# A mixture of experts in a graph layer: rows scattered into sorted order, or tokens found by one-hot matmuls and gathered tile by tile

## The chip, the core and the metric

The kernel runs on one core of a Trainium2 chip. The metric is the device time of one execution in microseconds; lower is better. A core has five engines that run their own instruction streams and meet at semaphores: TensorE (PE; its weight loads are listed as PEld), VectorE (DVE), ScalarE (ACT), GpSimd (POOL) and SyncE (SP), which here only issues DMAs. DMAs move data between the core's memory (SBUF) and device memory; TensorE writes to PSUM.

## The reference, cut to what matters

Two graph layers run over 2500 nodes of 256 numbers and 40000 edges. Each has a graph part with attention and then a mixture of experts. The change rewrites the mixture of the first layer, which computes for the normalised rows `tokens`:

```python
logits = tokens @ router_w.T                      # 8 experts
probs = softmax(logits); rw, re = top_k(probs, 2); rw = rw / max(rw.sum(-1), 1e-12)
combine = zeros((N, E)).at[arange(N)[:, None], re].set(rw)
out = tokens
for e in range(E):
    h = gelu(tokens @ w1[e] + b1[e])              # 256 x 256
    y = h @ w2[e] + b2[e]                         # 256 x 256
    out = out + combine[:, e:e + 1] * y
```

So each token goes to two experts of eight. The result is added to `x`.

## The kernel before

The program is a chain of blocks; each block gives every engine its instructions and ends with a barrier of all engines. In order: loads; first layer norm; sums over neighbours (`neighbour_sums`, in which SP also fills two blank tables in device memory); `linear_attention`; `sage_and_mix`; a layer norm; `mixture`; then the second layer with its edge messages, attention and a mixture of one expert.

`state` holds a row of 515 numbers for each node: x, the normalised row xn, a one, a share and a number; a tile is 125 nodes, and there are 20 tiles. `xn_T` holds the normalised rows turned.

`mixture` (L1316 to L1562) works like this. TensorE makes the logits with the tokens as stationary and 8 router columns as moving operand, 20 tiles times two halves of 128 (L1459). Meanwhile POOL adds xn to x in 20 additions (L1403), and VectorE writes the node numbers into `state` (L1516). `Gate` (L1156) takes the softmax and the two best experts on VectorE. `Dispatch` (L1215) counts the tokens of each expert by two matmuls with a lower triangle and with ones, and gives each token and choice a slot in a table sorted by expert, in which an expert's part begins at a multiple of 125 rows; `way.slot` is that slot, `way.owner` the expert of each tile of the table.

Then POOL scatters the rows (259 numbers: xn, one, share, number) into the table in device memory, 20 tiles for the first choice and, after VectorE has added 2500 to all numbers, 20 tiles for the second (L1408). SP waits for all of them (L1381) and loads the table back in groups of four tiles (`load_rows`, L48, two DMAs each). While the scatters run, VectorE and SP work out which sets of edges each node tile needs (`EdgeLanes`, here `lanes`: L1099 to L1153), which only the second layer uses.

The tile loop goes over 48 tiles of 125 rows. TensorE turns four tiles at a time (L1428), multiplies by w1 with the weights as stationary operand (L1441, the result is hidden by tokens), and by w2 with the hidden values as stationary operand (L1451). VectorE copies the owner's w1 and its bias into a ring of three (L1512), adds b2 (L1550) and takes the row numbers out of the loaded rows (L1544), for which it first waits until the answers of the group before last are written (L1543). ScalarE copies the turned rows (L1484) and does the gelu with its bias (L1494). POOL scatters the answers by row number, and blank rows are out of bounds and dropped (L1415). At the end SP loads the answers by node (L1392), and VectorE adds them with their shares (L1559).

The diff's other places: `Blanks` (L140), whose `choice_rows` is the blank table of this mixture, and `linear_attention` (L731), where VectorE normalises and POOL applies gain and shift tile by tile, before TensorE's sums and three short products close the block.

## Time and profile before

| | us |
|---|---|
| median of 3 runs (1887.09 to 1891.33) | 1887.75 |
| the profiled execution: its own time | 1888.61 |
| the profiled execution: its span in the trace | 1886.8 |

| engine | busy us | share of the span | instructions |
|---|---|---|---|
| PE (matmul) | 1417.6 | 75% | 7482 |
| PEld (weight load) | 973.7 | 52% | 7482 |
| DVE | 802.1 | 43% | 2407 |
| ACT | 472.7 | 25% | 929 |
| POOL | 607.4 | 32% | 702 |

The mean granted TensorE clock of that execution is 0.865 of full speed. Times in the profile count from the start of the span; the execution's own time is 1.8 us longer than the span. A share of busy time is an average over stages with different limits, so what a stage is worth is read from its own stretch. An instruction of POOL that issues an indirect DMA is counted as busy while POOL makes that DMA; the transfer itself follows.

### The profile page before, as it was taken

To read this page: it belongs to the slowest core of one execution; us is meant where nothing else is said; L and a number is where in the kernel's file an instruction comes from. 1 tells how busy PE (TensorE), PEld (TensorE's weight loads), DVE (VectorE), ACT (ScalarE), POOL (GpSimd) and SP (SyncE) were. 2 spreads that over 40 slices of the span, in tenths; PEclk is the share of its full clock that TensorE was granted. 3 is DMA by queue.
4 is the path that set the end of the run, shared out by engine and by line. 5 is a ranking of instruction groups with operands and counts; after the bars stand their busy time and mean duration, and the time that the engine had idled before them with its cause. 6 is when DMAs were issued, how large, how long until landed. Compare 5 with 4: busy or idle time off the path is not lost. (4 is left out here: it accounts for less than half of the span.)

```text
span 1886.8 us, 22463 instructions
## 1 busy us (share of the span) xinstructions
PE 1417.6 (75%) x7482; PEld 973.7 (52%) x7482; DVE 802.1 (43%) x2407; ACT 472.7 (25%) x929; POOL 607.4 (32%) x702
## 2 busy tenths in 40 slices
PE   1999999756850388157888988998778699159998
PEld 1566669323650277045665665676446433036655
DVE  4699991484672033532322322223488700201101
ACT  1355551111210133011222222222341232012121
POOL 0111100076037455106665665665203000401112
PEclk9999999875855699577898988898888899679999
DMA  3830000300033343544545555554100250322120
GB/s 70 177 116 2 2 2 2 80 1 9 0 122 76 81 104 95 111 130 152 178 161 173 178 178 175 169 188 129 35 1 1 49 175 0 82 71 62 37 58 10
DMA packets 94398, 162.30 MB, mean 86 GB/s; under 512 B 25697, under 2 KB 67126, under 8 KB 89037
## 3 DMA queue, kind: packets, MB, share of 16 engines
q1 hardware_dynamic: 59927, 101.55, 18.7%
q0 software_dynamic: 34352, 59.22, 10.8%
q8 instruction: 68, 1.11, 0.3%
q14 instruction: 51, 0.42, 0.1%
HBM read 126.57 MB, written 36.05 MB: 86 GB/s over the span
## 5 line engine op out<-in xcount | busy, mean ns | idle before, releaser
L1676 PE MATMUL em_projected<-em_w,em_attr 128*128 128x256 f32 x1252 | 337.4, 418 | 81.0 <-issue 64.6
L1662 POOL DMA_INDIRECT em_gathered<-edge_table,el_which x313 | 297.7, 951 | 170.8 <-DVE em_hidden L1747 91.1
L1676 PEld LDWEIGHTS em_projected<-em_w,em_attr 128*128 128x128 f32 x1252 | 257.6, 209 | 158.6 <-issue 120.0
L1747 DVE TENSOR_TENSOR em_hidden<-em_projected,em_gathered 128x512 f32<-128x512 f32 (+1 forms) x157 | 104.3, 687 | 256.4 <-DMA el_firsts<-el_found_dram 115.2
L2282 PE MATMUL oe_up<-xn_T,oe_w 128*128 128x500 f32 x384 | 167.9, 596 | 9.9 <-DMA oe_b<-in_ffn_b_T 6.2
L418 DVE TENSOR_SCALAR nm_hot_key<-nm_key_order,nm_key_now 125x500 bf16<-125x500 int16 x500 | 174.2, 348 | 0.0
L1767 ACT ACTIVATE em_hidden<-em_hidden 128x512 f32<-128x512 f32 (+1 forms) x157 | 97.4, 629 | 297.7 <-DVE em_hidden L1747 243.5
L462 PE MATMUL nm_acc<-nm_hot_key,nm_hot_a 125*125 125x500 bf16 x500 | 161.4, 399 | 0.4
L417 DVE TENSOR_SCALAR nm_hot_a<-nm_order,nm_key_now 125x125 bf16<-125x125 int16 x500 | 128.5, 257 | 0.0
L2282 PEld LDWEIGHTS oe_up<-xn_T,oe_w 128*128 128x128 f32 x384 | 74.0, 194 | 97.9 <-issue 89.2
L2358 ACT ACTIVATE oe_hidden<-oe_up,oe_b 128x500 f32<-128x500 f32 x96 | 64.9, 677 | 178.2 <-PE oe_up L2282 178.1
L462 PEld LDWEIGHTS nm_acc<-nm_hot_key,nm_hot_a 125*125 125x125 bf16 x500 | 61.4, 134 | 78.0 <-DVE nm_hot_key L418 69.0
L2321 PE MATMUL oe_down<-oe_wd,oe_hidden 128*125 x448 | 97.9, 379 | 0.9 <-ACT oe_hidden L2358 0.9
L2267 POOL DMA_INDIRECT out<-xn_T,oe_number x28 | 33.4, 1194 | 194.8 <-DVE xn_T L2406 135.6
L1428 PE MATMUL mx_turned<-ident,mx_rows 125*128 125x125 f32 x96 | 15.9, 292 | 101.1 <-DMA mx_rows<-choice_rows 86.1
L2403 DVE TENSOR_TENSOR xn_T<-oe_down,oe_bd 125x256 f32<-125x256 f32 x28 | 11.9, 425 | 186.1 <-PE oe_down L2321 186.1
L2321 PEld LDWEIGHTS oe_down<-oe_wd,oe_hidden 128*125 128x125 f32 x448 | 83.6, 188 | 13.8 <-issue 1.7
L405 POOL TENSOR_TENSOR nm_key_now<-ek_keys,ek_window_base 125x10 f32<-125x10 f32 x100 | 27.8, 278 | 195.1 <-DVE nm_hot_key L418 187.9
L535 ACT ACTIVATE nm_adj_T<-nm_acc 125x500 f16<-125x500 f32 x100 | 60.6, 606 | 87.7 <-PE nm_acc L462 87.7
L1415 POOL DMA_INDIRECT mx_answers<-mx_result,mx_number x48 | 57.8, 1205 | 71.5 <-DVE mx_result L1550 57.4
L217 PE MATMUL ln_turned<-ident,state 125*128 125x125 f32 x160 | 27.8, 346 | 57.9 <-DVE state L205 57.9
L1428 PEld LDWEIGHTS mx_turned<-ident,mx_rows 125*128 125x128 f32 x96 | 11.9, 151 | 106.7 <-DMA mx_rows<-choice_rows 86.5
(386 smaller groups left out, 2347.5 us busy)
## 6 DMA issues: line engine op xcount, KB each, us to landing
em_attr<-in_edge_attr_sets SPq DMA_DIRECT2D x39, 1024.0 KB
oe_wd<-in_ffn_Wd SPq DMA_DIRECT2D x8, 1024.0 KB, 11.5
best_rows<-blank SPq DMA_DIRECT2D x1, 7041.0 KB
choice_rows<-blank SPq DMA_DIRECT2D x1, 6070.3 KB
mx_rows<-choice_rows SPq DMA_DIRECT2D x12, 453.2 KB
em_gathered<-edge_table,el_which POOLq DMA_INDIRECT x313
state<-in_x SPq DMA_DIRECT2D x2, 2240.0 KB
mx_answer<-mx_answers SPq DMA_DIRECT2D x10, 448.0 KB
```

Of the source, the lines that this page charges most:

```text
L417: nc.vector.tensor_scalar(hot_a[:, n % RING, :], order[:], key_now[:, w_ % KEY_RING, s, 1:2], None, ALU.is_equal)
L418: nc.vector.tensor_scalar(hot_key[:, n % RING, :], key_order[:].rearrange("p b d -> p (b d)"), key_now[:, w_ % KEY_RING, s, 0:1], None, AL ...
L462: nc.tensor.matmul(acc[:, w_ % 2, 0:KEYS], hot_a[:, n % RING, :], hot_key[:, n % RING, :], start=(s == 0), stop=(s == SPAN - 1)).then_inc( ...
L535: nc.scalar.activation(adj_T[:, t % 2, :, j * WINDOW:(j + 1) * WINDOW], acc[:, w_ % 2, 0:KEYS].rearrange("p (b d) -> p b d", b=TILES), ACT ...
L1415: nc.gpsimd.indirect_dma_start(out=answers, out_offset=bass.IndirectOffsetOnAxis(ap=number[:, (i // QUAD) % 2, i % QUAD:i % QUAD + 1].bitc ...
L1662: nc.gpsimd.indirect_dma_start(out=gathered[:, n % GATHERED, :], out_offset=None, in_=table, in_offset=bass.IndirectOffsetOnAxis(ap=lanes. ...
L1676: last = nc.tensor.matmul(projected[:, k % BANKS, n % 2, :], blocks[:, n % SET_BLOCKS, f, :], w1[:, f, :], start=(f == 0), stop=(f == KB - 1))
L1747: nc.vector.tensor_tensor(pair_slots(k), projected[:, k % BANKS, 0:width, :], gathered[:, at:at + width, :], ALU.add).then_inc(pre_ready, 1)
L1767: nc.scalar.activation(pair_slots(k), pair_slots(k), ACT.Relu).then_inc(hidden_ready, 1)
L2282: last = nc.tensor.matmul(up[:, i % 2, 0:CHUNK], w1[:, k, m * 128:(m + 1) * 128], columns[:, k, :], start=(k == 0), stop=(k == KB - 1))
L2321: last = nc.tensor.matmul(down[:, i % 2, 0:DIM], hidden[:, n % 2, m, j * P:(j + 1) * P], wd[:, bass.ds(experts[j] * (HB * DIM) + m * DIM, ...
L2358: nc.scalar.activation(hidden[:, n % 2, m, :], up[:, i % 2, 0:CHUNK], ACT.Gelu, bias=b1[:, m:m + 1]).then_inc(hidden_ready, 1)
```

## The change

The mixture no longer has a sorted table of rows in device memory. The normalised rows are stored there in node order (`xn_rows`). A new helper `Origins` finds, for each row of each sorted tile, which token stands in it: the slot of a token and choice is split into tile (slot >> 7) and row (slot & 127), both are written as one-hot vectors, and 40 matmuls sum the token's place in the node tile plus one and its node tile into a table of 128 rows by tiles (`found`). Sorted tiles have 128 rows, so there are at most 47. POOL gathers each tile's rows from `xn_rows` by node, six tiles ahead, and scatters its answers, in one order.

In the loop the tokens, turned, are the stationary operand of both products, and the weights are the moving one, read at the owner's place; so w1 is not copied, hidden values come out as tokens by hidden, VectorE adds b1 (loaded to all partitions) before ScalarE's gelu, and the hidden values are turned by TensorE and copied by VectorE before the second product. The router's 8 columns, padded to 32, are stationary, and 500 tokens are moving; four chunks write to four lanes of 32 partitions. ScalarE copies the logits and TensorE turns them. The lanes of the edges move to `linear_attention`. The biases b1 and b2 come as one broadcast each.

```diff
@@ Blanks @@
-        self.choice_rows = p.nc.dram_tensor("choice_rows", [self.many * P, ROW - DIM], F32).ap()
-        for rows, parts, columns in ((self.choice_rows, 120, slice(DIM, ROW)), (self.best_rows, 100, slice(0, ROW))):
...
@@ linear_attention @@
+        lanes.enter(p, scope)
                 load_rows(sp, x[:], A["x"].rearrange("(t p) d -> p t d", p=P), reloaded)
+                lanes.sync_first(sp)
+                lanes.sync_last(sp)
                 sp.wait_ge(loaded, 6 * 16)
...
                     normalise(g)
+                lanes.vector_steps(dve)
+                lanes.vector_last(dve)
             @block.gpsimd
             def _(pool):
+                lanes.pool_steps(pool)
...
@@ new: Origins @@
+    def vector_first(self, dve):
+        dve.wait_ge(self.made, 1)
+        nc.vector.tensor_copy(self.row_order[:], self.row_order_i[:])
+        nc.vector.tensor_copy(self.tile_order[:], self.tile_order_i[:])
+        nc.vector.tensor_copy(self.part[:], self.part_i[:])
+        nc.vector.tensor_copy(self.source[:], self.source_i[:])
+
+    def vector_steps(self, dve, slots):
+        nc, chain, n = self.nc, self.chain, self.top * TILES
+        nc.vector.tensor_scalar(self.tile_i[:], slots, 7, None, ALU.arith_shift_right)
+        chain.tick(nc.vector.tensor_scalar(self.row_i[:], slots, 127, None, ALU.bitwise_and))
...
+        nc.vector.tensor_tensor(self.hot_tile[:], self.tile_order[:].unsqueeze(1).broadcast_to([P, n, self.tiles]),
+                                self.tile[:].unsqueeze(2).broadcast_to([P, n, self.tiles]), ALU.is_equal).then_inc(self.tiles_hot, 1)
+        dve.wait_ge(self.tiles_hot, 1)
+        nc.vector.tensor_tensor(self.values[:, 1], self.hot_tile[:], self.source[:].unsqueeze(2).broadcast_to([P, n, self.tiles]),
+                                ALU.mult).then_inc(self.parted, 1)
+        for q in range(4 * self.top):
+            mine = slice(q * 5, (q + 1) * 5)
+            nc.vector.tensor_tensor(self.hot_row[:, mine], self.row_order[:].unsqueeze(1).broadcast_to([P, 5, 128]),
+                                    self.row[:, mine].unsqueeze(2).broadcast_to([P, 5, 128]), ALU.is_equal).then_inc(self.rows_hot, 1)
...
+    def tensor_steps(self, pe, found):
+        pe.wait_ge(self.parted, 2)
+        for j in range(n):
+            if j % 5 == 0:
+                pe.wait_ge(self.rows_hot, j // 5 + 1)
+            last = nc.tensor.matmul(found, self.hot_row[:, j, :], self.values[:, :, j, :], start=(j == 0), stop=(j == n - 1))
...
@@ mixture, SP @@
-                sp.dma_start(router[:], by_block(A["router_T"])).then_inc(router_loaded, 16)
+                sp.wait_ge(cleared, 1)
+                sp.dma_start(router[:, :, 0:EXPERTS], by_block(A["router_T"])).then_inc(router_loaded, 16)
+                load_rows(sp, xn_rows.rearrange("(t p) d -> p t d", p=P), xn[:, :, 0:DIM], stored)
...
@@ mixture, POOL @@
-                for n in range(TOP):
-                    pool.wait_ge(rows_numbered, n + 1)
-                    for t in range(TILES):
-                        nc.gpsimd.indirect_dma_start(out=sorted_rows, ...)
+                pool.wait_ge(stored, 32)
+                pool.wait_ge(origin.ready, 1)
+                for i in range(TILED + RING):
+                    if i < TILED:
+                        if i >= RING:
+                            pool.wait_ge(turn_ready, i - RING + 1)
+                        nc.gpsimd.indirect_dma_start(
+                            out=rows[:, i % RING, :], out_offset=None, in_=xn_rows, in_offset=bass.IndirectOffsetOnAxis(
+                                ap=origin.node[:, i:i + 1].bitcast(mybir.dt.uint32), axis=0)).then_inc(got[i % RING], 16)
+                    j = i - RING
+                    if j >= 0:
+                        pool.wait_ge(result_ready, j + 1)
+                        nc.gpsimd.indirect_dma_start(out=answers, ...).then_inc(written[j % RESULTS], 16)
...
@@ mixture, TensorE @@
-                for t in range(TILES):
-                    for k in range(KB):
-                        last = nc.tensor.matmul(logits[:, t, :], xn_T[:, k, t * P:(t + 1) * P], router[:, k, :],
+                for first, last_chunk in ((0, 4), (4, CHUNKS)):
+                    for k in range(KB):
+                        for q in range(first, last_chunk):
+                            lane = q % 4 * LANE
+                            last = nc.tensor.matmul(banks[lane:lane + LANE, 4 + q % 4, 0:CHUNK] if q < 4 else banks[0:LANE, 3, 0:CHUNK],
+                                                    router[:, k, :], xn_T[:, k, q * CHUNK:(q + 1) * CHUNK], ...)
...
+                for i in range(-3, TILED):
+                    if i + 3 < TILED:
+                        turn(i + 3)
+                    if 0 <= i + 2 < TILED:
+                        experts[(i + 2) % 3] = owner(pe, i + 2)
+                        raise_up(i + 2, experts[(i + 2) % 3])
+                    if 0 <= i + 1 < TILED:
+                        turn_back(i + 1)
+                    if i >= 0:
+                        bring_down(i, experts[i % 3])
...
@@ mixture, VectorE @@
-                lanes.vector_steps(dve)
...
+                nc.vector.memset(router[:], 0.0).then_inc(cleared, 1)
+                origin.vector_first(dve)
+                gate.vector_steps(dve, logits, logits_ready, CHUNKS)
                 way.vector_steps(dve, gate)
+                origin.vector_steps(dve, way.slots[:])
...
+                origin.vector_last(dve, found)
```

## Rows read from the trace of the kernel before

**Rows 1.** Busy time by stretch of the mixture, with TensorE's clock and the DMA share

```profile
core 0: us, PE busy (x) PEld busy (x) DVE busy (x) ACT busy (x) POOL busy (x), PEclk, DMA share, GB/s
528.70:546.90 18.20, 16.37 (x80) 16.27 (x80) 13.66 (x3) 1.28 (x1) 14.95 (x30) 0.57 0.87 260
546.90:567.80 20.90, 2.47 (x8) 2.09 (x8) 16.42 (x60) 0.34 (x1) 0.01 (x1) 0.50 0.12 49
567.80:637.30 69.50, 0.00 (x0) 0.00 (x0) 8.64 (x40) 0.00 (x0) 48.41 (x40) 0.50 0.31 77
637.30:764.90 127.60, 101.06 (x672) 89.83 (x672) 41.84 (x106) 45.21 (x121) 57.85 (x48) 0.94 0.35 91
764.90:796.00 31.10, 0.00 (x0) 0.00 (x0) 17.72 (x40) 0.00 (x0) 0.00 (x0) 0.50 0.74 165
```

**Rows 2.** Timeline of the router's stretch: start, us, engine, line, operation, idle before

```profile
530.09 13.69 POOL L1403 TENSOR_TENSOR state<-state 125x256 f32<-125x256 f32 x20
530.30 13.52 DVE L1516 CAST state<-mx_node_i 125x20 f32<-125x20 int32 x1
530.50 16.37 PE L1459 MATMUL mx_logits<-mx_router,xn_T 128*125 128x8 f32 x80 [2.52 <-DMA mx_router<-in_router_T]
...
543.73 0.16 DVE L1192 CAST mg_order<-mg_order_i 125x8 f32<-125x8 int32 x1
...
546.90 0.32 DVE L1195 COPY mg_raw<-mx_logits 125x160 f32<-125x160 f32 x1 [3.02 <-PE mx_logits L1459]
```

**Rows 3.** Timeline from the last slot to the first result

```profile
567.79 1.39 POOL L1408 DMA_INDIRECT choice_rows<-state,md_slot  x1 [24.01 <-DVEq L1313]
...
637.33 0.32 SPq L52 DMA_DIRECT2D mx_rows<-choice_rows  x1
642.07 1.09 PE L1428 MATMUL mx_turned<-ident,mx_rows 125*128 125x125 f32 x4 [86.14 <-DMA mx_rows<-choice_rows]
651.53 0.42 DVE L1550 TENSOR_TENSOR mx_result<-mx_down,mx_b 125x256 f32<-125x256 f32 x1 [8.94 <-PE mx_down L1451]
```

**Rows 4.** Groups of instructions from 525 to 795: count, busy us, mean ns, idle before

```profile
L1415 POOL DMA_INDIRECT mx_answers<-mx_result,mx_number x48 | 57.8, 1205 | 71.5 <-DVE mx_result L1550 57.4 <-issue 9.6 <-DVE mx_number L1544 4.5
...
L1408 POOL DMA_INDIRECT choice_rows<-state,md_slot x40 | 48.4, 1210 | 42.0 <-DVEq L1313 24.0 <-issue 14.9 <-DVE state L1530 3.1
...
L1550 DVE TENSOR_TENSOR mx_result<-mx_down,mx_b 125x256 f32<-125x256 f32 x48 | 20.4, 425 | 56.7 <-PE mx_down L1451 52.0 <-issue 4.7
```

**Rows 5.** Timeline of a group's start in the loop and of the loop's end

```profile
677.70 0.62 PE L1428 MATMUL mx_turned<-ident,mx_rows 125*128 125x125 f32 x4 [1.61 <-issue]
...
762.39 1.19 POOL L1415 DMA_INDIRECT mx_answers<-mx_result,mx_number  x1 [0.30 <-issue]
764.87 0.31 SPq L52 DMA_DIRECT2D mx_answer<-mx_answers  x1
```

**Rows 6.** Timeline of the edge stage's start and of the projection before it

```profile
822.33 14.08 PE L1600 MATMUL nf_projected<-em_w,xn_T 128*125 128x256 f32 x64 [0.35 <-DVE nf_rows L1609]
...
849.22 0.43 DVE L1737 TENSOR_TENSOR em_hot<-em_order,el_place 128x256 f32<-128x256 f32 x1
852.10 0.95 POOL L1662 DMA_INDIRECT em_gathered<-edge_table,el_which  x1 [0.30 <-issue]
853.75 0.69 DVE L1747 TENSOR_TENSOR em_hidden<-em_projected,em_gathered 128x512 f32<-128x512 f32 x1 [4.11 <-DMA em_gathered<-edge_table,el_which]
...
866.05 1.07 PE L1690 MATMUL em_lane_sum<-em_hidden,em_hot 128*32 128x256 f32 x16
```

**Rows 7.** Timeline of the edge lanes, first reduction and last load

```profile
568.62 0.68 DVE L1102 TENSOR_REDUCE el_low<-el_by_lane 80x2 f32<-80x512 int32 x1
...
587.92 0.21 SPq L1089 DMA_DIRECT2D el_firsts<-el_found_dram  x1
```

**Rows 8.** Timeline of the end of the linear attention

```profile
429.62 5.09 DVE L832 TENSOR_TENSOR la_kv<-la_kv,la_std 125x512 f32<-125x512 f32 x3
...
454.95 0.60 ACT L876 ACTIVATE mixer<-la_product 128x512 f32<-128x512 f32 x1 [3.87 <-PE la_product L802]
```

More of the change, by code:

```diff
@@ L1215, with __init__ @@
 class Dispatch:
-    def __init__(self, p, c, scope, name, top):
-        self.nc, self.c, self.top = p.nc, c, top
-        self.tiles = (top * NODES + EXPERTS * (P - 1)) // P
+    def __init__(self, p, c, scope, name, top, rows=P, before=None, number=None):
+        self.nc, self.c, self.top, self.rows = p.nc, c, top, rows
+        self.tiles = (top * NODES + EXPERTS * (rows - 1)) // rows
         sb = lambda n, shape, dtype=F32: p.sb(f"{name}_{n}", shape, dtype, scope)
@@ L1335, in mixture @@
-        w1 = sb("w1", [128, EXPERTS * W1])
+        router = sb("router", [128, KB, LANE])
+        logits_T = sb("logits_T", [EXPERTS, NODES])
+        w1 = sb("w1", [128, EXPERTS * KB * DIM])
         w2 = sb("w2", [128, EXPERTS * KB * DIM])
-        b2 = sb("b2", [P, EXPERTS * DIM])
-        w1_now = [sb(f"w1_now{u}", [128, W1]) for u in range(AHEAD + 1)]
-        rows = sb("rows", [P, 2, QUAD, SENT])
-        rows_T = sb("rows_T", [128, 2, KB, CHUNK])
-        hidden = sb("hidden", [128, 2, KB, P])
@@ new lines, in mixture @@
+        rows = sb("rows", [128, RING, DIM])
+        rows_T = sb("rows_T", [128, 2, KB * 128])
+        hidden = sb("hidden", [128, 2, DIM])
+        hidden_T = sb("hidden_T", [128, 2, KB * 128])
+        result = sb("result", [128, RESULTS, DIM])
+        answer = [xn[:, :, 0:DIM], sb("answer", [P, TILES, DIM])[:]]
+        cleared, router_loaded, w_loaded, stored = sem("cleared"), sem("router_loaded"), sem("w_loaded"), sem("stored")
+        routed, logits_kept, logits_ready, based = sem("routed"), sem("logits_kept"), sem("logits_ready"), sem("based")
@@ L1378, in _ @@
[L1378 to L1387 removed]
+                    mine = slice(e * KB * DIM, (e + 1) * KB * DIM)
@@ L1411, in _ @@
-                for i in range(SORTED):
-                    pool.wait_ge(number_ready, i // QUAD + 1)
-                    pool.wait_ge(result_ready, i + 1)
-                    nc.gpsimd.indirect_dma_start(out=answers, out_offset=bass.IndirectOffsetOnAxis(
-                        ap=number[:, (i // QUAD) % 2, i % QUAD:i % QUAD + 1].bitcast(mybir.dt.uint32), axis=0),
-                        in_=result[:, i % RESULTS, :], in_offset=None, bounds_check=TOP * NODES - 1,
-                        oob_is_err=False).then_inc(written[i % RESULTS], 16)
+                pool.wait_ge(stored, 32)
@@ L1444, in raise_up, with turn_back @@
                     last.then_inc(up_ready, 1)
-                def bring_down(i, expert):
+                def turn_back(i):
                     pe.wait_ge(hidden_ready, i + 1)
                     if i >= 2:
+                        pe.wait_ge(back_kept, i - 1)
+                    for k in range(KB):
+                        last = nc.tensor.transpose(back[:, i % 2, k * 128:(k + 1) * 128], hidden[:, i % 2, k * 128:(k + 1) * 128], c.ident[:])
+                    last.then_inc(back_ready, 1)
@@ L1449, in bring_down @@
+                def bring_down(i, expert):
+                    pe.wait_ge(back_kept, i + 1)
+                    if i >= 2:
                         pe.wait_ge(result_ready, i - 1)
-                    for m in range(KB):
-                        last = nc.tensor.matmul(down[:, i % 2, 0:DIM], hidden[:, i % 2, m, :],
-                                                w2[:, bass.ds(expert * (KB * DIM) + m * DIM, DIM)], start=(m == 0),
-                                                stop=(m == KB - 1))
+                    for k in range(KB):
+                        last = nc.tensor.matmul(down[:, i % 2, 0:DIM], hidden_T[:, i % 2, k * 128:(k + 1) * 128],
+                                                w2[:, bass.ds(expert * (KB * DIM) + k * DIM, DIM)], start=(k == 0), stop=(k == KB - 1))
@@ L1461, in _ @@
+                for q in range(CHUNKS):
+                    pe.wait_ge(logits_kept, q + 1)
+                    for t in range(q * 4, (q + 1) * 4):
+                        last = nc.tensor.transpose(logits[:, t, :], logits_T[:, t * P:(t + 1) * P], c.ident[:EXPERTS, :EXPERTS])
                     last.then_inc(logits_ready, 1)
                 way.tensor_steps(pe, gate)
-                pe.wait_ge(way.ready, 1)
+                origin.tensor_steps(pe, found)
+                pe.wait_ge(origin.ready, 1)
```

300 lines of the change are left out of this document (154 added, 146 removed).

## The prediction

> **What bounds the kernel now.** Read the table of busy time by stage first, because the page's shares average over stages with different limits. In [rows 1] the mixture shows as five stretches. From 528.7 to 546.9 TensorE runs the router; from 546.9 to 567.8 VectorE alone works (16.4 of 20.9 us); from 567.8 to 637.3 TensorE and ScalarE do nothing and POOL is busy 48.4 of 69.5 us, with DMA at 31%; from 637.3 to 764.9 TensorE is busy 101 of 127.6 us; from 764.9 to 796.0 the answers come back. So this block's 267 us are a chain of stages with one engine each, and the stage of 69.5 us is bound by neither arithmetic nor bandwidth. The timeline tells by what: two sets of 20 scatters issued by POOL [rows 3]. The first sits at 567.79, the row loads that wait for the last at 637.33, and the first transpose at 642.07. By the groups of lines [rows 4] one such issue takes 1210 ns; the next starts 0.30 us behind it, so 20 need 30 us and two rounds 60; the rest are waits for them to land.
>
> **The change, part by part.** The sum is made against the profiled execution: span 1886.8 us, its own time 1888.61 us, against a median of 1887.75 us in the runs shown, so 0.9 us above the median.
>
> *Router.* It needs 80 matmul instructions of 0.36 us at the low clock now, from 530.50 to 546.87, and VectorE reads the logits at 546.90 [rows 2]. The change streams 500 columns per instruction: 16 for four chunks in four lanes and 4 for the fifth. The nearest row of lanes is the edge sum, 16 instructions of 256 columns in 1.07 us [rows 6]: 0.067 us each at 2.4 GHz, so 0.26 us for 500 columns at 1.2 GHz. That gives 4.2 us, plus 4 x 0.83 for the fifth chunk, plus copies and 20 small transposes of some 4 us: logits at about 542 (541 to 545) with the router's load 0.2 us later for the wait on the memset. But that isn't what ends last. POOL's 20 additions start at 530.09 and keep VectorE's cast of 20 columns waiting for 13.52 us, to 543.82 [rows 2]. The change leaves these additions in place and puts four more casts of that kind on VectorE ahead of the gate. I take it that they wait too: 543.8 plus five casts of 0.16 is 544.6, so the router gives 2.3 us and not 5. If no cast waited, the gate's first operations on two SBUF tensors still would.
>
> *Gate and dispatch* are the same instructions: 20.9 us from 546.90 to POOL's start at 567.79 [rows 2, 3]. They end at 565.5.
>
> *Finding the tokens (added).* VectorE runs four small operations (0.8 us with their waits), one-hots of 40 x 47 = 1880 elements, their product with the source, and 8 one-hots of 640 elements. The nearest row is the edge stage's one-hot, 256 elements in 0.43 us [rows 6], of which some 0.16 is fixed (the cast of 8 numbers in [rows 2] takes that): 1.04 ns an element. So 2.1 + 2.1 + 8 x 0.8 = 10.6 us. Were two-byte operands twice as fast, it would be 5.5; no row has them with a repeated operand, so I take the full price and keep the other end. ScalarE's share runs beside. The 40 matmuls of 94 columns follow the one-hots, and the last five end about 1 us after them, while the gate's five share operations run; then six operations of 0.2. Together 13.5 us: the first gather starts at T0 = 579.0. In the same time SP writes 2.56 MB of rows and loads 6.3 MB of weights and biases; at the 260 GB/s of that stretch [rows 1] this is 34 us, done near 565. Uncovered, it would cost its excess over 579.
>
> *The scatter (removed)* stood between 567.79 and 642.07. In its place the first gather takes 0.95 us, and its rows can be used 1.9 us later: in the edge stage the gather before that of 852.10 ended 0.30 us ahead of it, at 851.80, and VectorE's sum that waited for it began at 853.75 [rows 6]: the first transpose is at 581.9.
>
> *The tile loop.* Before, 48 tiles took from 642.07 to 763.58 [rows 3, 5]. TensorE stood 1.61 us at each group start [rows 5]. Now POOL issues a gather and a scatter for each of 47 tiles in one order. A gather of 128 rows: 0.95 + 0.30 us. For a scatter of 128 rows there is no row, only scatters of 125 (1.205, [rows 4]) and gathers of 128. Its bounds are 0.95 and 1.21; I take 0.95, since both scatters of 125 rows cost the same whatever they carry (1036 or 1024 bytes a row), so that the count of rows looks to be the price, not direction or bytes. The period is 2.50 us (2.75 at the other end). The Trainium skill, page "DMA: Bandwidth & Descriptors", section "Why a DMA increments its semaphore by 16 and not by 1", says that a DMA is dealt to the largest number of engines up to 16 that divides its slowest dimension, so 5 for 125 rows and 16 for 128; by that the sum would be the one I take, and by direction 9.6 us more. No trace here shows which.
>
> TensorE's step per tile: four transposes at 0.155 (0.62 for four) and two products of 4 instructions of 0.22 (64 in 14.08, [rows 6]): 2.38 us, just below POOL's 2.50. VectorE adds two sums of 0.425 [rows 4] and a copy, 1.3 us, and ScalarE two passes of about 0.4. The copy of w1 and the loads of row groups vanish; a register load per tile and engine comes in their place, beside other work as long as POOL is the bound.
>
> Start: first transpose to the end of the first result took 9.9 us (642.07 to 651.95, [rows 3]); scatter 0 is then at 581.9 + 9.9 = 591.8. From there 40 periods: 691.8 at scatter 40. Tail: gather 46 started 1.25 before that, lands at 693.4; four steps and the last result's chain take about 7.4, the scatter 0.95, its landing 1.3 (as 763.58 to 764.87, [rows 5]): answers are loaded at 703.1. Before, that was 764.87: a gain of 61.8 us. The answer stage of 31 us [rows 1] is the same.
>
> *The lane ranges* move to linear attention. In the mixture they were hidden under the scatters: 568.62 to the last load's issue at 587.92 [rows 7], plus 2.5 for landing and 0.6 for three operations, 22.4 us. There they start when VectorE is free at 434.71, which gives 457.1; that block ends at 455.55 now [rows 8]. POOL's additions there hold their casts back, and the casts hold POOL's last products back by about 1 us, while SP's round trips are shorter in a quiet queue. I add 1.6 us (0 to 5).
>
> *The fill of one blank table* vanishes beside the neighbours' sums, whose engines wait for no such DMA: nothing.
>
> Sum: -61.8 + 1.6 = -60.2; 1888.6 - 60.2 = 1828.4, or 1827.6 from the median. I say 1828.5.
>
> **Rivals.**
> A. Scatters stay at 1.21 us although they have 128 rows: 40 x 0.25 = 10 more, 1838. For it: all scatters of the trace cost this and no gather does.
> B. TensorE becomes the bound: register loads fall between transposes and product, as the 1.61 us at the group starts are made of four of them. 2.38 + 0.4 = 2.8, or 2.9 with a wait: 40 x 0.3 to 0.4 = 12 to 16 more, 1842. Against it: TensorE's sequencer can run ahead if the rows are there.
> C. The lanes don't run side by side: 20 x 0.83 = 16.6, logits at 552, gate 7.4 later: 1836. Against it: the edge sum's row.
> D. Slower than before: POOL's order makes a ring. Scatter j stands ahead of gather j+7 and waits for a result that needs gather j+3. That costs nothing while gather to result stays under three periods and an issue (8.75 us; by the rows 0.95 + 1.9 + 2.4 + 0.9 = 6.2). From 13.3 us the period is 4.0, 40 periods cost 60 more and the gain is gone; at 15 us (4.6) the time is 1912. It needs landings of over 9 us; the trace shows 1.9 for gathers.
> E. VectorE locks POOL out: in [rows 2] one of the two keeps the other waiting. If each of the three operations per tile stopped POOL for its 0.42 us, the period would be 3.76 and the time 50 later, 1879. Against it: the edge stage's sums read PSUM, as these do, and the gathers beside them stay at 0.95 + 0.30 [rows 6]. The Trainium skill, page "SBUF — State Buffer", section "SBUF: two separate sides", has this rule: a DMA issued by POOL can't write its descriptors while VectorE runs an operation that takes both read ports. By that rule these operations, with one operand in PSUM, would not stop it, and the row agrees.
>
> **How the numbers follow.** Forecast 0.50 (1821 to 1835: one-hots at half price -5, lane ranges +3, tail and start 4 either way); A 0.22; B 0.12; C 0.05; E 0.03; D 0.04; the rest, 0.04, is something smaller on either side of the forecast. The range 1820 to 1846 takes in A, B and C. Measurement tells 0.2%, about 4 us, from no change. Faster by more 0.95, within it 0.01, slower 0.04.
>
> **What would show it.** The first gather at 579 plus the shift of linear attention; one-hots of 640 elements at 0.8 us; POOL's issue of scatters at 0.95 or 1.2; the period of gathers at 2.5 with TensorE waiting for gathers and not for ScalarE or VectorE; the gate's first copy right after POOL's last addition; the answers loaded 60 us earlier. I would be wrong if the period were above 3 us, or if one-hots and finding took over 20 us.

## The result and the profile after

The changed kernel took 1857.69 us (median of 8 runs, 1854.79 to 1861.66), the kernel before 1889.15 in the same runs: a ratio of 0.9837, 95% interval 0.9819 to 0.9855. The forecast was 1828.5 with a range up to 1846. So the gain is real, but at 31.5 us it is little more than half of the forecast's 60.2, and the time lies outside the range. The profiled execution took 1854.23 us with a span of 1852.2; against the one before that is 34.4 us where 60.2 were worked out.

The stages first, cut as in [rows 1]: router until VectorE reads the logits, gate and dispatch, finding of the tokens up to the first gather, first gather to scatter 0, scatter 0 to scatter 40, the rest until the answers are loaded, the answers. Columns as there.

```profile
527.20:536.71 9.51, 7.54 (x40) 3.43 (x40) 2.86 (x7) 4.18 (x6) 9.38 (x21) 0.81 0.82 246
536.71:562.00 25.29, 2.47 (x8) 2.09 (x8) 20.89 (x58) 0.34 (x1) 5.64 (x9) 0.50 0.75 259
562.00:576.02 14.02, 4.57 (x40) 2.92 (x40) 12.66 (x26) 1.86 (x1) 0.00 (x1) 0.50 0.00 0
576.02:588.84 12.82, 9.10 (x38) 6.94 (x39) 2.53 (x7) 4.23 (x9) 6.86 (x8) 0.68 0.25 72
588.84:713.91 125.07, 103.02 (x483) 79.99 (x482) 47.21 (x120) 31.59 (x80) 79.64 (x80) 0.93 0.26 81
713.91:728.10 14.19, 9.49 (x47) 7.14 (x45) 6.01 (x15) 2.44 (x6) 6.96 (x7) 0.98 0.11 25
728.10:760.00 31.90, 0.00 (x0) 0.00 (x0) 17.72 (x40) 0.00 (x0) 0.00 (x0) 0.50 0.74 161
```

The stage of 69.5 us in which POOL scattered rows is gone. Each stage beside its forecast:

| | forecast, us | measured, us |
|---|---|---|
| router, gate and dispatch (before 39.1) | 36.8 | 34.8 |
| finding the tokens | 13.5 | 14.0 |
| first gather to scatter 0 | 12.8 | 12.8 |
| forty tiles, scatter 0 to scatter 40 | 100.0 | 125.1 |
| scatter 40 to the answers' load | 11.3 | 14.2 |

The mixture up to the answers' load takes 200.9 us; 236.2 before, 174.4 forecast. Nearly all that is missing is in the forty tiles.

Timelines of the gate's start and of the tokens' finding (start, us, engine, line, operation, idle before):

```profile
528.65 13.70 POOL L1490 TENSOR_TENSOR state<-state 125x256 f32<-125x256 f32 x20
530.70 0.75 DVE L1197 CAST mg_order<-mg_order_i 125x8 f32<-125x8 int32 x1
536.71 0.33 DVE L1200 COPY mg_raw<-mx_banks 125x160 f32<-125x160 f32 x1 [5.26 <-PE mx_banks L1555]
537.42 5.11 DVE L1204 TENSOR_TENSOR mg_raw<-mg_raw,mg_peak 125x160 f32<-125x160 f32 x1
...
562.66 2.12 DVE L1371 TENSOR_TENSOR mo_hot_tile<-mo_tile_order,mo_tile 125x1880 bf16<-125x1880 bf16 x1
566.85 5.96 DVE L1378 TENSOR_TENSOR mo_hot_row<-mo_row_order,mo_row 125x640 bf16<-125x640 bf16 x8
576.02 1.17 POOL L1497 DMA_INDIRECT mx_rows<-mx_xn_rows,mo_node  x1 [33.67 <-DVE mo_node L1394]
588.84 1.03 POOL L1503 DMA_INDIRECT mx_answers<-mx_result,mo_number  x1 [4.13 <-DVE mx_result L1633]
```

The five casts took 0.75 us at most; the gate's first operation on two SBUF operands took 5.11 us, until POOL's last addition.

In the loop, POOL's issues by groups from 588 to 728 (count, busy us, mean ns, idle before and what ended it):

```profile
L1503 POOL DMA_INDIRECT mx_answers<-mx_result,mo_number x47 | 47.5, 1011 | 43.3 <-DVE mx_result L1633 22.9 <-issue 20.4
L1497 POOL DMA_INDIRECT mx_rows<-mx_xn_rows,mo_node x40 | 39.1, 977 | 12.2 <-issue 10.1 <-DVE mx_result L1633 1.5 <-PE mx_banks L1514 0.6
```

A scatter of 128 rows takes 1.01 us, a gather 0.98; with 0.30 behind each, POOL needs 2.59 us a tile, 104 us for forty. The other 21 are in the main waits for results. Where these come from shows in the timeline, in a piece of 6 us of which there are some ten (`remote` is the profile's word where it finds no instruction that ended a wait):

```profile
592.91 1.03 PE L1539 MATMUL mx_banks<-mx_w,mx_hidden_T 128*128 x4
593.57 0.42 DVE L1628 COPY mx_hidden_T<-mx_banks 128x256 f32<-128x256 f32 x1
593.78 0.38 PE L1514 MATMUL mx_banks<-ident,mx_rows 128*128 128x128 f32 x2
594.06 1.01 POOL L1503 DMA_INDIRECT mx_answers<-mx_result,mo_number  x1 [0.30 <-issue]
595.38 0.98 POOL L1497 DMA_INDIRECT mx_rows<-mx_xn_rows,mo_node  x1 [0.30 <-issue]
596.09 0.42 DVE L1633 TENSOR_TENSOR mx_result<-mx_banks,mx_b 128x256 f32<-128x256 f32 x1 [2.10 <-remote]
597.32 1.01 POOL L1503 DMA_INDIRECT mx_answers<-mx_result,mo_number  x1 [0.96 <-issue]
597.49 0.39 ACT L1588 ACTIVATE mx_rows_T<-mx_banks 128x256 f32<-128x256 f32 x1 [3.39 <-PE mx_banks L1514]
598.01 1.13 PE L1522 MATMUL mx_banks<-mx_w,mx_rows_T 128*128 x4 [1.65 <-issue]
```

The product of L1539 ends at 593.94 and VectorE is free at 593.99; its sum on it begins at 596.09, 2.1 us late. The turned rows of L1514 end at 594.16, ScalarE is free, and its copy begins at 597.49, 3.3 us late; then TensorE itself has to wait, since every hand-over is two tiles deep. What VectorE hands to POOL in the same piece is on time: the sum ends at 596.51 and POOL's scatter begins at 597.32, as in quiet steps (588.01 and 588.84). So in this piece only what TensorE finishes is late. TensorE's later work isn't: by the timeline its next three groups begin at 594.00, 594.90 and 595.12, before VectorE sees the product of 593.94.

### The profile page after: what moved, and what is told of

It is laid out like the page before. It is cut to its first block and busy times, and to the rows that moved or that the text cites. A ratio compares the mean times of both kernels' runs of the same rounds, so it can differ in the third digit from the quotient of the medians.

```text
span 1852.2 us, 22416 instructions
## 1 busy us (share of the span) xinstructions
PE 1428.7 (77%) x7374; PEld 963.7 (52%) x7374; DVE 821.9 (44%) x2462; ACT 470.3 (25%) x909; POOL 593.8 (32%) x711
## 5 line engine op out<-in xcount | busy, mean ns | idle before, releaser
L1758 PE MATMUL em_projected<-em_w,em_attr 128*128 128x256 f32 x1252 | 331.3, 413 | 78.4 <-issue 63.4
L417 DVE TENSOR_SCALAR nm_hot_key<-nm_key_order,nm_key_now 125x500 bf16<-125x500 int16 x500 | 178.1, 356 | 0.0
L416 DVE TENSOR_SCALAR nm_hot_a<-nm_order,nm_key_now 125x125 bf16<-125x125 int16 x500 | 132.4, 265 | 0.0
L787 PE MATMUL la_projected<-la_w_kv,xn_T 128*125 128x512 f32 x80 | 44.4, 692 | 28.5 <-DVE la_kv L818 18.0
L2342 POOL DMA_INDIRECT best_rows<-state,od_slots x20 | 23.9, 1193 | 131.7 <-DVEq L1319 125.9
L1522 PE MATMUL mx_banks<-mx_w,mx_rows_T 128*128 x188 | 55.3, 420 | 8.7 <-issue 7.0
```

Of the source, the lines that this page charges most:

```text
L416: nc.vector.tensor_scalar(hot_a[:, n % RING, :], order[:], key_now[:, w_ % KEY_RING, s, 1:2], None, ALU.is_equal)
L417: nc.vector.tensor_scalar(hot_key[:, n % RING, :], key_order[:].rearrange("p b d -> p (b d)"), key_now[:, w_ % KEY_RING, s, 0:1], None, AL ...
L1522: last = nc.tensor.matmul(up[:, i % 2, 0:DIM], rows_T[:, i % 2, k * 128:(k + 1) * 128], w1[:, bass.ds(expert * (KB * DIM) + k * DIM, DIM)] ...
L1758: last = nc.tensor.matmul(projected[:, k % BANKS, n % 2, :], blocks[:, n % SET_BLOCKS, f, :], w1[:, f, :], start=(f == 0), stop=(f == KB - 1))
```

## The experiments

The unit below is the mean step between results, from the first and last of the 47 sums of VectorE in each trace (their difference over 46); here is that row of the changed kernel, by the view of the tile of results. 724.2 less 587.6 is 136.6, a step of 2.97 us. A burst is a stretch of late results, seen as single steps above 3.3 us; all single steps are differences of neighbouring starts in the timeline.

```profile
L1633 DVE TENSOR_TENSOR mx_result<-mx_banks,mx_b x47: 414/425/427, 587.6 to 724.2; 128x256 f32<-128x256 f32 x47
```

### Rings, register loads, hand-overs, or POOL's DMAs

Deeper rings:

```diff
-    TOP, RING, RESULTS = 2, 6, 4
+    TOP, RING, RESULTS = 2, 12, 8
```

> The gathers run twelve tiles ahead instead of six and the results have eight places instead of four; nothing else of the loop is changed (the answers of the second choice take the place of the weights in SBUF to make room). Theory R, the rings couple POOL to the results: POOL then goes on at its own 2.60 us a tile, the stretch from scatter 0 to scatter 40 falls from 125 to about 104 us, and the time from 1858 to about 1837. Theory L, TensorE's finished work becomes visible to ScalarE and VectorE 2 to 4 us late some ten times, and with hand-overs two deep TensorE itself stops: its order is the same here, so the stretch stays within 3 us of 125 and the time within 4 us of 1858.

1854.89 us, ratio 0.9829 (0.9806 to 0.9853), a step of 2.89; scatter 0 to scatter 40 took 121.8 us (595.58 to 717.38), 3.3 less than in the changed kernel, where theory R gave 21. Theory R falls.

No register loads:

```diff
-            return engine.value_load(way.owner[0:1, i:i + 1], min_val=0, max_val=EXPERTS - 1)
+            return i * EXPERTS // TILED
```

> The owner of a tile is not read from the table by TensorE and VectorE; the address of weights and biases is fixed by the tile's place (six tiles to an expert), so the loop has no register loads. Left out is the table's owner, all other work is the same. Theory G, the register loads stand between the products and cost the step: TensorE stops no more, the period falls to POOL's 2.60 us and the time to about 1837. Theory L: the loads cost little, the period stays at 2.9 to 3.1 us, the time at 1852 to 1858.

1845.12 us, ratio 0.9769 (0.9748 to 0.9790), 12.6 us below the changed kernel by the medians, 9.1 by the spans of the profiled executions (1843.1 and 1852.2). The step is 2.81; scatter 0 to 40 took 119.0 us, 6 less than in the changed kernel, where theory G gave 21. So the register loads have a part, more than theory L gave them, but the long steps stay, up to 6.4 us. What is quicker are the short steps by which TensorE catches up behind them (down to 1.0 us here, 1.4 to 1.6 in the changed kernel).

A spread order, with four places in SBUF for what was two deep, and the rings of the first run:

```diff
-                        turn(i + 3)
-                        raise_up(i + 2, experts[(i + 2) % 3])
-                        turn_back(i + 1)
-                        bring_down(i, experts[i % 3])
+                        turn(i + 6)
+                        raise_up(i + 4, experts[(i + 4) % 5])
+                        turn_back(i + 2)
+                        bring_down(i, experts[i % 5])
```

> TensorE's order is spread: in one step it turns tile i+6, raises tile i+4, turns back tile i+2 and brings down tile i (it was i+3, i+2, i+1, i), and the turned rows, the hidden values and the turned hidden values have four places in SBUF instead of two; PSUM stays two deep. The gathers run twelve ahead, as in the run with deeper rings. Theory L: each hand-over now has two steps, 4.3 us, instead of one, which covers a lateness of 2 to 4 us; the period falls towards POOL's 2.60 us, the stretch from scatter 0 to scatter 40 to 104 to 110 us, the time to 1836 to 1844. Theories R and G: no more than the run with deeper rings, or none.

1849.74 us, ratio 0.9792 (0.9776 to 0.9809); a step of 2.82, scatter 0 to 40 in 121.7 us, the longest step 8.5. Some 5 us below the run with deeper rings by the medians, not 15: two steps of slack don't cover the lateness, and the longest step has grown (7.2 before it). The trace is of the slowest of the five executions, 1858.52 us, so its steps may be worse than usual. By the order of the steps a fixed delay of 2 to 4 us would have been covered; that is argued, not tried.

POOL out of the loop:

```diff
-                        nc.gpsimd.indirect_dma_start(out=rows[:, i % RING, :], ...)
+                        sp.dma_start(rows[:, i % RING, :], xn_rows[i * 50:i * 50 + 128, :]).then_inc(got[i % RING], 16)
-                        nc.gpsimd.indirect_dma_start(out=answers, ...)
+                        sp.dma_start(answers[j * 128:(j + 1) * 128, :], result[:, j % RESULTS, :]).then_inc(written[j % RESULTS], 16)
```

> POOL issues nothing in the loop: SP loads 128 neighbouring rows a tile and stores the results in the tile's own rows of a longer table, with the same six and four places and the same waits. Left out is which rows are read and written; bytes and arithmetic are the same. Theory P, the lateness of TensorE's results comes with POOL's indirect DMAs: it is gone, the period falls to TensorE's 2.17 to 2.3 us, the forty tiles take 87 to 92 us instead of 125, and the time is 1818 to 1825. Theory L without POOL as the cause (TensorE's own hand-overs): bursts of 2 to 4 us stay, the period stays at 2.8 to 3.0 and the time at 1850 to 1857.

1814.64 us, ratio 0.9596 (0.9573 to 0.9620), and a step of 2.12. In the stretch from 592 to 680 TensorE has no gap at full clock (columns as in the first table):

```profile
592.00:680.00 88.00, 88.00 (x488) 75.65 (x488) 47.92 (x122) 32.37 (x81) 0.00 (x0) 1.00 0.39 119
```

and the same stretch of the changed kernel:

```profile
592.00:680.00 88.00, 70.58 (x332) 55.58 (x332) 32.34 (x82) 21.79 (x55) 55.19 (x56) 0.92 0.25 83
```

Register loads, rings and hand-overs are all still there in the run without POOL. So TensorE's own step is 2.17 us, and it loses nothing as long as POOL issues no indirect DMA.

### Which DMAs, and why

Gathers alone:

> The scatters of the loop are left out, and the answers are loaded from the normalised rows instead; POOL issues the gathers alone. If the gathers are what makes TensorE's results late: bursts of over 3.3 us between results stay, the period of results is 2.6 to 3.0 us though POOL needs only 1.28 a tile. If the scatters are: no bursts, period 2.2 us, forty tiles in 88 us. If both count by their number: about half as many bursts, period 2.4 to 2.5.

1819.98 us (one execution), a step of 2.14, and no step above 3.4.

Scatters alone:

> SP loads 128 neighbouring rows a tile in place of POOL's gather; POOL scatters as before. Left out is which rows are read. If the gathers are the cause: no bursts, period 2.17 to 2.25 us, the time near 1818. If the scatters are: bursts stay, period 2.6 to 3.0, time 1840 to 1855. If both count by their number: period 2.4 to 2.5, time near 1830.

1814.65 us (one execution), a step of 2.12, none above 2.53. The stretch from 592 to 680, of the run with gathers alone and of that with scatters alone:

```profile
592.00:680.00 88.00, 87.48 (x476) 74.94 (x476) 47.67 (x121) 31.98 (x80) 34.96 (x37) 0.98 0.21 57
```

```profile
592.00:680.00 88.00, 88.00 (x490) 75.68 (x488) 47.77 (x122) 32.42 (x81) 39.15 (x41) 1.00 0.35 111
```

None of the three answers that were foreseen: either kind by itself leaves the step at 2.14 or 2.12, and both together cost 0.8 us a step. With one a tile POOL pauses in nearly every step (the run with gathers alone has 36 waits for TensorE from 592 to 680, 45.4 us); with two it goes on without a break until a result is missing. The next run has gathers alone, but without a break:

```diff
+                for i in range(TILED):
+                    if i >= 4:
+                        pool.wait_ge(spared[i % 4], 16 * (i // 4))
+                    nc.gpsimd.indirect_dma_start(out=spare[:, i % 4, :], ...).then_inc(spared[i % 4], 16)
```

> As the run in which SP loads and stores plain rows and POOL does nothing in the loop, but POOL issues 47 gathers into a spare buffer that nobody reads, one behind the other, 47 times 1.28 = 60 us from the first gather's place on; nobody waits for them. Theory P, POOL's gathers make TensorE's results late although they are not on its data path: bursts of over 3.3 us between results in the first 60 us, none behind, and the forty tiles take 95 to 105 us instead of 88. If it is TensorE's or ScalarE's waiting for gathered rows: no bursts at all, period 2.12 us as in that run.

1862.08 us (one execution), 47 us above the run without them. From 591.12 to 641.9 there are two steps, of 30.2 and 20.6 us; behind them the steps are back at 2.17, none above 2.64. The first forty steps took 133.8 us, far more than the 95 to 105 foreseen. In the timeline, while POOL issues a gather each 1.25 us:

```profile
588.24 0.38 PE L1524 MATMUL mx_banks<-ident,mx_rows 128*128 128x128 f32 x2
596.02 0.38 ACT L1598 ACTIVATE mx_rows_T<-mx_banks 128x256 f32<-128x256 f32 x1 [10.42 <-issue]
596.55 2.07 PE L1532 MATMUL mx_banks<-mx_w,mx_rows_T 128*128 x4 [7.93 <-issue]
604.51 0.42 DVE L1631 TENSOR_TENSOR mx_hidden<-mx_banks,mx_b 128x256 f32<-128x256 f32 x1 [12.97 <-remote]
604.97 0.42 ACT L1601 ACTIVATE mx_hidden<-mx_hidden 128x256 f32<-128x256 f32 x1 [8.56 <-issue]
605.44 0.69 PE L1541 MATMUL mx_banks<-ident,mx_hidden 128*128 128x128 f32 x2 [6.82 <-ACT mx_hidden L1601]
```

From TensorE to ScalarE 7.4 us pass (588.62 to 596.02), from TensorE to VectorE 5.9 (598.62 to 604.51); from VectorE to ScalarE 0.04 and from ScalarE to TensorE 0.05. The four products of L1532 take 2.07 us and not 1.03, as TensorE mostly stands and its granted clock is 0.50 from 592 to 640; the waits are several times that. Nobody waits for these gathers, and TensorE does nothing in the meantime. So theory P holds in a sharper form: POOL's indirect DMAs without a break hold back what TensorE hands over, and in these lines that alone. The lateness outlasts them: POOL's last gather is issued by 633.98, and VectorE's copy at 641.51 still stands 2.5 us behind the products that it reads (638.34 to 639.03).

POOL busy, without DMAs:

```diff
+                for i in range(180):
+                    nc.gpsimd.memset(idle[:], 0.0).then_inc(paused, 1)
+                    pool.wait_ge(paused, i + 1)
```

> As the run in which SP loads and stores plain rows, but POOL makes 180 blanks of 128 x 256 numbers, one behind the other, through the whole loop, and issues no DMA. If POOL's indirect DMAs are the cause and not its being busy: steps stay at 2.17 us, no bursts, the time at 1808 to 1816. If any work of POOL makes TensorE's results late: steps over 3.3 us come, time above 1830.

1813.10 us (one execution), a step of 2.12, none above 2.52, with POOL busy for half of the stretch:

```profile
592.00:680.00 88.00, 88.00 (x489) 75.65 (x488) 48.14 (x122) 32.44 (x81) 43.55 (x140) 1.00 0.38 119
```

So blanks, at half of POOL's time, aren't the cause; other work of POOL, or more of it, wasn't tried.

### How much of a break

```diff
                             in_offset=None, bounds_check=TOP * NODES - 1, oob_is_err=False).then_inc(written[j % RESULTS], 16)
+                        nc.gpsimd.memset(idle[:], 0.0).then_inc(paused, 1)
+                        pool.wait_ge(paused, j + 1)
```

> Behind each scatter POOL makes a blank of 128 x 256 numbers, about 0.3 us, and waits for it; so POOL's own period is 2.9 to 3.0 us instead of 2.60. If TensorE's results are late because POOL issues without a break (theory P), one break per tile lets them through: no steps over 3.3 us, all near 2.95, TensorE's clock at full, and forty tiles in 116 to 119 us in spite of the slower POOL (125 now), time 1848 to 1856. If a break of 0.3 us isn't enough, or POOL's share of time counts (67% instead of 76%): bursts stay beside the longer period, forty tiles in 130 to 140 us, time 1862 to 1872.

1848.56 us (one execution): faster with a slower POOL. The longest step is 5.1 us, only one is above 5 (six are in the changed kernel), and scatter 0 to 40 took 120.5 us, against 115.8 for POOL's own forty periods of 2.895. Steps above 4 us are nine in both kernels, so the bursts are weaker, not gone, and the expected even steps of 2.95 didn't come. POOL's waits for results from 588 to 728 (total us, times, longest), of the changed kernel and of this one, where 4.1 us of each are the wait ahead of scatter 0:

```profile
POOL mx_answers L1503 <- DVE mx_result L1633: 22.9, 10, 4.1
```

```profile
POOL mx_answers L1506 <- DVE mx_result L1638: 5.9, 2, 4.1
```

All of POOL's idle time ahead of its scatters there, 0.30 us an issue included, is 43.3 us and 26.7. TensorE's clock differs too. In the stretch from 592 to 680 of this run

```profile
592.00:680.00 88.00, 73.00 (x358) 54.81 (x356) 34.55 (x87) 22.98 (x59) 68.09 (x90) 1.00 0.26 87
```

the granted clock is 1.00, against 0.92 in the changed kernel (shown above), which as a mean of the two levels, 1.2 and 2.4 GHz, is some 14 of 88 us at the lower one, an estimate. So slower products have a part in what the break gains. They aren't what makes results late: six steps above 4 us stand in this stretch at the full clock.

The same blank behind gathers too:

> The same blank behind each scatter and each gather: POOL's own period is 3.2 to 3.3 us. By theory P: no bursts, steps of 3.2 to 3.3 us throughout, forty tiles in 128 to 132 us, time 1858 to 1864. If bursts come with any two indirect DMAs a tile: steps over 4 us remain and the time is above 1870.

1878.92 us (one execution), a step of 3.47. The waits for the blanks made POOL's own period 3.73 us instead of 3.3, and what that adds is above what it saves. Beside steps near that period two of 6.4 and 6.3 us remain, so theory P's even steps didn't come: a break behind each DMA still lets single results be late, and how long it would have to be isn't shown.

A blank of 128 x 8 numbers:

> The break behind each scatter is a blank of 128 x 8 numbers instead of 128 x 256, some 0.1 us, so POOL's own period is 2.65 to 2.7 us. If any break lets TensorE's signals through: no steps over 4.5 us, forty tiles in 107 to 112 us, time 1836 to 1842. If the length of the break counts: bursts as without it, forty tiles in 118 to 127 us, time 1848 to 1860.

1862.04 us, ratio 0.9845 (0.9826 to 0.9864), a step of 2.94, ten steps above 5 us. From a scatter's end to the next gather it is 0.30 us without a blank, 0.40 with this one and 0.60 with the long one. The length counts, then: of these two, 0.1 us more isn't enough.

A gather waits for the turn three tiles before it:

```diff
-                        if i >= RING:
-                            pool.wait_ge(turn_ready, i - RING + 1)
+                        if i >= 3:
+                            pool.wait_ge(turn_ready, i - 2)
```

> A gather waits until TensorE has turned the tile three before it, instead of six before it; rings and order are the same. So POOL stops as soon as TensorE's signals are a step late, and doesn't go on for six tiles. By theory P the lateness then doesn't build up: steps over 4 us go, the mean period is 2.65 to 2.85 us, time 1842 to 1852. If only the sum of POOL's work counts, or the lead is needed for landings (1.9 us): period 2.95 or more, time 1856 or above.

1855.52 us, ratio 0.9833 (0.9802 to 0.9863), a step of 3.00, with steps up to 7.2. No change: ahead of its gathers POOL never stood longer than 0.30 us, so the new wait was met already when POOL came to it, and that is no break.

### The additions, and versions

The additions of xn on VectorE, ahead of the gate:

```diff
-                    nc.gpsimd.tensor_tensor(x[:, t, :], x[:, t, :], xn[:, t, 0:DIM], ALU.add).then_inc(based, 1)
+                    nc.vector.tensor_tensor(x[:, t, :], x[:, t, :], xn[:, t, 0:DIM], ALU.add).then_inc(based, 1)
```

> POOL's twenty additions of xn to x are made by VectorE ahead of the gate instead. In the changed kernel the gate's first operation with two SBUF operands took 5.1 us, until POOL's last addition ended; VectorE needs 20 times some 0.42 us for them, 8.4 us, while it waits for the logits anyway. If the lock between POOL and VectorE is what held the gate: the gate ends 4 to 5 us earlier, the time falls by 4 to 5 us to 1853. If the gate waited for something else, or the additions on VectorE end after the logits: within 2 us of 1858.

In the timeline:

```profile
531.19 6.79 DVE L1602 TENSOR_TENSOR state<-state 125x256 f32<-125x256 f32 x20
539.49 0.32 DVE L1204 TENSOR_TENSOR mg_raw<-mg_raw,mg_peak 125x160 f32<-125x160 f32 x1
```

The gate's operation takes 0.32 instead of 5.11 us, and from the router's first product to the first gather it is 42.1 us (531.23 to 573.30) instead of 46.9 (529.13 to 576.02): the wait beside POOL's additions was there and is gone. But the time is 1856.92, ratio 0.9821 (0.9795 to 0.9847), not told from 1857.69: the profiled loop took 141.4 us from first to last result, 4.8 more than in the changed kernel. Whether the earlier start caused that, or the bursts just fell otherwise, stays open.

Additions and break:

> The additions on VectorE and the break of 0.3 us, in the changed kernel's order. The break alone gave forty tiles in 120.5 us, and the additions start the first gather some 4.5 us earlier: the time is 1842 to 1847. If the break's gain was luck of one execution: 1850 or above.

1848.53 us, ratio 0.9779 (0.9759 to 0.9799), a step of 2.86. Its interval lies below the changed kernel's (0.9819 to 0.9855). So the break's gain holds over four executions. The time is above the 1842 to 1847 that were foreseen for both, and the same as with the break alone, so the additions' 4.8 us aren't seen here either.

Spread order and additions:

> The spread order of the earlier run (i+6, i+4, i+2, i with four places in SBUF), a gather waiting for the turn six before it, and the twenty additions on VectorE. By theory P and the runs so far: 4 us from the additions, 5 to 8 from the spread order, together 1845 to 1850; if the shorter lead also takes the bursts away, 1838 to 1844. If the parts don't add up: 1850 or above.

1842.89 us, ratio 0.9781 (0.9738 to 0.9824), a step of 2.79. That is in the range given for bursts that are gone, but they are not: eight steps are above 5 us, the longest 8.6. So the time came out, and not for that reason.

All three:

> The spread order with gathers ten tiles ahead, the additions on VectorE, and the break of 0.3 us behind each scatter. If break and spread order work on the same lateness from both ends, POOL's 2.90 us is the period throughout: forty tiles in 116 to 118 us, no waits of POOL for results, time 1836 to 1842. If they don't add up: as with additions and break alone, 1843 or above.

1849.78 us, ratio 0.9784 (0.9763 to 0.9806). The step is 2.71, the shortest with both kinds of DMA, and scatter 0 to scatter 40 took 117.1 us as foreseen, but the first result comes 18.0 us behind the first gather instead of 11.6 (592.1 and 574.11; 587.6 and 576.02), as the spread order fills longer and POOL issues ten gathers before anything. So the parts don't add up. All three versions beat both kernels by the medians; which of them is best isn't told by these runs.

## Why the prediction was wrong, point by point

- **The step that failed** is the tile loop: "The period is 2.50 us (2.75 at the other end)". Forty tiles took 125.1 us, 3.13 each. Of the 25 us that are missing, 3.6 are POOL's own issue, 2.59 instead of 2.50. The other 21.5 are in the main waits of POOL for results, because TensorE's finished work reaches ScalarE and VectorE late while POOL issues two indirect DMAs a tile without a break: without them TensorE's chain steps at 2.12 us, with them at 2.97. The sum took POOL's issue as a price that only POOL pays. The tail, 2.9 us longer, has a lateness of the same kind: scatter 41 waits 2.7 us for its result.
- **What bounds the kernel before, and the scatter** that vanishes: right; the stage of 69.5 us is replaced by 14.0 of finding and 12.8 of filling, where 13.5 and 12.8 were forecast.
- **Router**: the place was right, the size not. Router, gate and dispatch gave 4.3 us instead of 2.3. The casts were not held; the gate's first operation on two SBUF operands was, as the fallback in the text said. The Trainium skill, page "SBUF — State Buffer", section "SBUF: two separate sides", calls the pair of ports that VectorE and GpSimd share an exclusive lock, also for a VectorE operation with two SBUF inputs against a GpSimd operation that reads SBUF; the 5.11 us agree that the two exclude each other, and so do the 0.32 with the additions on VectorE. By that section of the Trainium skill whichever starts first has the pair for its whole instruction; here VectorE's operation stood through some seven of POOL's additions of 0.69 us, so the wait is longer than for one instruction, and the measurement decides.
- **Rival A** (scatters at 1.21 us): false. 1.011 us for 128 rows against 1.205 for 125 [rows 4]. The Trainium skill's rule that was cited, page "DMA: Bandwidth & Descriptors", section "Why a DMA increments its semaphore by 16 and not by 1", a split by the divisor of the slowest dimension, agrees with these times; over how many engines a DMA went, no row here shows. The price of this rival stands as 10 us in one place of the prediction and as 9.6 in another; 40 x (1.205 - 0.95) is 10.2.
- **Rival B** (TensorE the bound by register loads, 2.8 to 2.9 a step, 1842): near in size, wrong in the main cause. Without the loads the step is still 2.81. They cost 9 to 13 us of the time, but only beside POOL's DMAs: the run without POOL keeps them at a step of 2.12. TensorE's own 2.38 us a tile, the base of this rival, were 2.17.
- **Rival D** (POOL's order as a ring): false as priced. The deeper rings gave 3 us at most. Its mechanism, POOL waiting for a result, is what the waits show, but TensorE's waits for gathers add up to 1.9 us at most from 588 to 728, while its results came late.
- **Rival E** (VectorE locks POOL out): false, POOL's issues stay at 0.98 and 1.01 us beside VectorE. The interference runs the other way, and to another engine.
- **Rival C** (the router's lanes one behind the other): false, 20 products in 5.24 us.
- **The lane ranges**: 1.6 us were added. From VectorE's last sum to the last copy of that block it is 20.56 us (433.42 to 453.98) against 20.24 [rows 8]: 0.3.
- **The fill of one blank table** was put at nothing. VectorE's last sums there begin 1.30 us earlier (428.32 against 429.62 [rows 8]); whether for that reason wasn't tried.
- **Answers**: 32.1 us until the next block (728.10 to 760.21) against 31.1; forecast the same.
- **What should show it wrong**, a period above 3 us, did.

Could it have been read ahead? In part. The edge stage issues two gathers of 128 rows per sum, and VectorE's sums there wait, in the kernel before, by the view of waits from 850 to 1310, for a DMA that landed long before that stretch:

```profile
DVE em_hidden L1747 <- DMA el_firsts<-el_found_dram: 115.2, 24, 10.5
```

In the changed kernel the same waits, from 815 to 1290, stand as

```profile
DVE em_hidden L1829 <- remote: 110.4, 24, 13.4
```

with the word that stands at late waits of the loop. That it is the same cause there was not tried. The prediction used that stage for its prices alone, and for the reading that POOL isn't slowed; it didn't ask what POOL does to others.

## What to carry to other kernels

A stream of indirect DMAs on POOL has a price that isn't on POOL: count how much of a step it is busy and whether it ever stops. One DMA in 2.17 us cost TensorE's chain nothing, two in 2.59 us took 0.8 us a step. So an engine order in which POOL is "just the bound" is to be priced above POOL's own sum where its indirect DMAs follow each other without a stop. Moving one of the two transfers to SP, where addresses allow it, can pay: with neighbouring rows loaded by SP and scatters alone on POOL the step was 2.12 us. So can a break, which gave 9 us here although it is more work for POOL. When a wait is put down to "remote" or to a DMA long done, look at what issues without a pause beside it.

## What the runs showed of the hardware that was not expected

- With POOL issuing gathers each 1.25 us, what TensorE finished was seen 5.9 to 7.4 us late by VectorE and ScalarE; hand-overs among the other engines took 0.04 to 0.05 us at the same time. POOL busy half of the time with blanks does nothing of the kind.
- The receiver isn't what is late. In the piece of the changed kernel above, the trace's semaphore records have the signal of the product of 593.94 at 595.98, and VectorE begins 0.11 us behind it; the signal of the turn of 594.16 is at 597.41, and ScalarE begins 0.08 us behind it. The ends of products are modelled, so whether a product or only its signal is late isn't told, nor through which path POOL acts.
- Recording may have a part, as every run here carries a trace. From 592 to 640 the semaphore records hold all 704 updates by DMAs (16 for each) in the run without POOL and 708 of 720 in that with blanks, but 166 of 480 in the changed kernel and 315 of 720 with scatters alone. So records are lost beside POOL's indirect DMAs, with late results and without; what the loop would take unrecorded isn't known.
- 0.30 us more between a scatter and the next gather weakened the lateness, 0.10 did not.
- A scatter took 974 ns where POOL issues no gathers and 1011 in the changed kernel, a gather 945 where it issues no scatters and 977 in the changed kernel.
- Before, a cast of 20 columns on VectorE stood through all of POOL's additions [rows 2]; after, five casts beside the same additions took 0.75 us at most. What tells them apart wasn't tried.
